# Two sets of semaphores used in turn, in place of a barrier between the bodies of a loop

**Profiler page.** The page is one execution under the profiler, slowest core; times in us unless marked ns, Lnnn a source line. Parts: engine busy times, 40 slices in busy tenths (PEclk is TensorE's granted clock), DMA queues, the critical chain, the costliest instruction groups (busy, mean ns, idle before and its releaser), DMA issues. The chain is left out here.

```text
span 6766.8 us, 106263 instructions
## 1 busy us (share of the span) xinstructions
PE 5308.8 (78%) x40130; PEld 3631.9 (54%) x40130; DVE 4721.1 (70%) x7338; ACT 3918.8 (58%) x9287; POOL 301.6 (4%) x239
## 2 busy tenths in 40 slices
PE   5688787877778877878877878877878787788866
PEld 3455555555555555555555555555555555555544
DVE  2666678676677676677676777666786766777765
ACT  3456555656556565556565656565566565566553
POOL 0000000000000000000000000000000000000000
PEclk8688888898888898888898888898888888888977
DMA  1111111111111111111111111111111111111110
GB/s 62 54 48 46 50 41 45 54 47 48 48 40 48 56 45 51 43 41 52 55 45 45 44 45 52 49 46 50 41 46 54 48 48 48 39 49 56 45 49 12
DMA packets 132076, 318.28 MB, mean 47 GB/s; under 512 B 12576, under 2 KB 80312, under 8 KB 123216
## 3 DMA queue, kind: packets, MB, share of 16 engines
q1 hardware_dynamic: 131536, 310.76, 14.0%
HBM read 267.69 MB, written 42.99 MB: 46 GB/s over the span
## 5 line engine op out<-in xcount | busy, mean ns | idle before, releaser
L1318 DVE TENSOR_TENSOR_SCAN second<-second 128x1024 f32<-128x1024 f32 x512 | 1153.6, 2279 | 21.3 <-ACT second L995 17.7
L995 ACT ACTIVATE second<-second,anew 128x255 f32<-128x255 f32 x2048 | 855.9, 509 | 191.5 <-DMA second<-dt_rows 191.1
L1311 DVE TENSOR_TENSOR second<-second 128x1024 f32<-128x1024 f32 x512 | 611.2, 1214 | 430.5 <-DMA second<-dx_rows 423.9
L1323 DVE TENSOR_TENSOR second<-second 128x1024 f32<-128x1024 f32 x512 | 633.9, 1263 | 0.1
L635 PE MATMUL ybank<-second,sumi 128*32 128x256 f32 x4096 | 373.1, 441 | 282.8 <-DVE second L1323 274.9
L1024 ACT ACTIVATE third<-bank,xnm 128x256 f32<-128x256 f32 x1024 | 396.7, 482 | 169.8 <-DVE xnm L1367 165.0
L868 ACT ACTIVATE first<-bank,nmx 128x256 f32<-128x256 f32 x512 | 246.9, 482 | 337.1 <-DVE nmx L1155 331.2
L1292 DVE SCALAR_TENSOR_TENSOR second<-second,convw 128x256 f32<-128x256 f32 x384 | 160.6, 481 | 396.4 <-ACT second L829 394.2
L397 PE MATMUL bank<-ident,x 128*128 128x128 f32 x640 | 125.0, 342 | 369.7 <-issue 223.4
L1367 DVE TENSOR_REDUCE xnm<-bank 128x4 f32<-128x1024 f32 x256 | 309.0, 1218 | 66.1 <-PE bank L669 66.1
L1482 POOL TENSOR_TENSOR x<-x,pbr 128x512 f32<-128x512 f32 x32 | 100.0, 3124 | 5147.5 <-DVE x L1135 5147.5
(11 more groups left out here) (291 smaller groups left out, 11944.9 us busy)
## 6 DMA issues: line engine op xcount, KB each, us to landing
second<-dt_rows SPq DMA_DIRECT2D x128, 512.0 KB
second<-dx_rows SPq DMA_DIRECT2D x128, 512.0 KB
first<-in_wproj SPq DMA_DIRECT2D x32, 1024.0 KB, 4.9
first<-in_wcols SPq DMA_DIRECT2D x32, 1024.0 KB, 4.9
second<-bc_rows SPq DMA_DIRECT2D x256, 128.0 KB, 3.0
dt_rows<-second SPq DMA_DIRECT2D x128, 128.0 KB
dx_rows<-second SPq DMA_DIRECT2D x128, 128.0 KB
x<-in_x SPq DMA_DIRECT2D x33, 256.0 KB, 2.8
```

Of the source, the lines that this page charges most:

```text
L995: last = A(dA[u % 2][:, g, 1:T], dtR[ct % 2][:, g, 1:T], ACT.Exp, scale=anew[:, 4 * ct + g, ng:ng + 1])
L1311: TTn(hs[u % 2], dxR[ct % 2], brep[:, ng, :].unsqueeze(1).to_broadcast([P, 4, T]), ALU.mult).then_inc(sig("dBx_ready"), 1)
L1318: dve.tensor_tensor_scan(flat, dA[u % 2].rearrange("p g t -> p (g t)"), flat, 0.0, ALU.mult, ALU.add).then_inc(sig("scanned"), 1)
L1323: TTn(hs[u % 2], hs[u % 2], crep[:, u % NP, :].unsqueeze(1).to_broadcast([P, 4, T]), ALU.mult).then_inc(sig("hc_ready"), 1)
```

**Starting point.**

- time, median of 3 runs: 6760.84 us (6754.34 to 6761.83)
- the profiled execution's own time: 6768.47 us
- its span: 6766.8 us
- TensorE (PE) busy: 5308.8 us, 78%
- VectorE (DVE) busy: 4721.1 us, 70%
- ScalarE (ACT) busy: 3918.8 us, 58%
- GpSimd (POOL) busy: 301.6 us, 4%
- mean granted TensorE clock: 0.869 of full speed

**Computes.**

```python
x = _layernorm(x + L0_attn(x))            # causal attention, 16 heads of 32
x = _layernorm(x + L0_xattn(x, ctx, ctx)) # mLSTM, 8 heads
x = _layernorm(x + L0_ffn(x))             # routed columns, top 1 of 16
x = _layernorm(x + L1_attn(x))            # Mamba, 512 channels, 16 states
x = _layernorm(x + L1_xattn(ctx, ctx, x)) # cross attention, 16 heads
x = _layernorm(x + L1_ffn(x))             # mixture of depths: attention on half of the tokens
```

```python
xz = x @ in_proj_w.T                      # xi and z
xc = silu(conv4(xi) + conv_b)
dt_lo, Bp, Cp = split(xc @ x_proj_w.T)
dt = softplus(dt_lo @ dt_proj_w.T + dt_proj_b)
h = exp(dt * A) * h + dt * Bp * xc        # a scan over the tokens
y = (sum(h * Cp) + Dp * xc) * silu(z)
out = y @ out_proj_w.T
```

**Patch.** Each engine's program is changed in the same way; here it is TensorE's. All semaphores that a body uses exist twice (`phases[0]` and `phases[1]`), and bodies use them in turn. A step named "turn" stands in the middle of ORDER: there each engine drains and adds to `passed`, and SyncE clears the other set and opens the gate of the next body. The loop now holds two bodies. Where a buffer or a bank is written first in a body, the writer waits for its last reader on the semaphores of the preceding body (`was`, `past`). ORDER itself is another list: besides the new step, many steps stand elsewhere, among them the tail.

```diff
-    mamba_x attn0_x mamba_xi xattn_x mamba_z xattn_c mamba_conv attn0_q mamba_bc xattn_q mamba_dt mamba_sp attn0_k
+    mamba_x attn0_x xattn_x mamba_xi mamba_z xattn_c mamba_conv attn0_q mamba_bc xattn_q mamba_dt mamba_sp attn0_k
...
+    mamba_s6 mamba_s7 mamba_y1 mlstm_x mamba_m8 mamba_m9 mamba_u8 turn mlstm_gates mamba_u9 mamba_c8 xattn_t7
...
-    ffn0_m3 mamba_m15 mamba_u14 mamba_u15 mamba_c14 mamba_c15 mamba_s13 ffn0_out mamba_s14 mamba_y3 moe_ln ffn0_ln
-    mamba_s15 mamba_out ffn0_res mamba_ln
+    mamba_m15 mamba_s13 mamba_u14 mamba_u15 mamba_c14 mamba_c15 moe_t3 ffn0_out mamba_s14 mamba_y3 ffn0_ln moe_o0
+    moe_o1 ffn0_res mamba_s15 mamba_out moe_out moe_y mamba_ln moe_ln
...
             def open(self, pe, name):
                 i, _, before, _ = self.at[name]
                 if before:
-                    pe.wait_ge(bank_free[before[0]], before[1])
+                    pe.wait_ge(self.phase.free[before[0]], before[1])
+                elif self.past and self.past.last[i]:
+                    before = self.past.last[i]
+                    pe.wait_ge(self.past.phase.free[before[0]], before[1])
                 return banks[i]
...
-                def run(steps):
-                    ring = Ring(steps)
+                def run(steps, before, k):
+                    sig, was = phases[k], phases[1 - k]
+                    past = Ring(before, was)
+                    ring = Ring(steps, sig, past)
+                    pe.wait_ge(gate(k), 1)
+                    pe.drain()
...
+                        if s == "turn":
+                            pe.drain().then_inc(sig("passed"), 1)
...
                         elif s == "mamba_x":
+                            pe.wait_ge(was("xF_ready"), 6)
                             transposes("x3T", x3)
...
                         elif s == "xattn_x":
+                            pe.wait_ge(was("x4_ready"), 2)
...
-                with pe.Fori(2, NB) as b:
-                    run(ORDER)
-                    pe.drain().then_inc(arrived, 1)
-                    pe.wait_ge(go, b + 2)
+                with pe.Fori(3, NB - 1, 2):
+                    run(ORDER, ORDER, 1)
+                    run(ORDER, ORDER, 0)
...
+                        if s == "turn":                       # SyncE
+                            if "ffn0_m0" in before:
+                                sp.wait_ge(was("x0_ready"), 16)
+                            if "moe_ln" in before:
+                                sp.wait_ge(was("stored"), 16)
+                            sp.wait_ge(sig("passed"), 4)
+                            sp.sem_clear(was.all)
+                            sp.sem_inc(gate(1 - k), 1)
```

More of the change, by code:

```diff
@@ L20 @@
 MASKED = -float(2 ** 126)
+SIGNALS = """
+    x0_ready cF_ready c4_ready xF_ready x4_ready xB_ready x3b_ready stored
+    statsF statsM statsB rstdF rstdM rstdB inverse_a inverse_t attn0_max score_max
+    row_ready er_ready lnf norm_ready norm_inverse hsq_ready hrs_ready hnT_ready
+    wproj_ready wcols_ready route_act route_dve ffn_pool
+    xp_zeroed mamba_act mamba_dve bc_stored bc_loaded rows_stored
+    dt_loaded0 dt_loaded1 dx_loaded0 dx_loaded1 dA_ready dBx_ready scanned hc_ready y_summed y_taken yb_ready
+    xattn_base fexp_ready gate_dve
+    passed
+""".split()
 FILLS = {
@@ L119, in part @@
 def part(*stages):
-    return [s for s in ORDER if any(s in st for st in stages)]
+    return [s for s in ORDER if s == "turn" or any(s in st for st in stages)]
 def build(nc, a, out):
@@ L298, in build, with __init__, __call__, gate @@
         s_set = sem("set_up")
[L300 to L312, removed]
+        arrived = sem("arrived")
+        class Phase:
+            def __init__(self, k):
+                self.full = [sem(f"bank_full{i}_{k}") for i in range(NBANK)]
+                self.free = [sem(f"bank_free{i}_{k}") for i in range(NBANK)]
+                self.chain = {n: sem(f"{n}_done_{k}") for n in ("dve", "act", "pool")}
+                self.signals = {n: sem(f"{n}_{k}") for n in SIGNALS}
+                self.other_gate = sem(f"gate_{1 - k}")
+                self.all = range(self.full[0].num, self.other_gate.num + 1)
+                assert len(self.all) == 2 * NBANK + 4 + len(SIGNALS)
+            def __call__(self, name):
+                return self.signals[name]
+        phases = [Phase(0), Phase(1)]
+        def gate(k):
+            return phases[1 - k].other_gate
+        setup_act, setup_dve, setup_pool = (sem(f"setup_{n}") for n in ("act", "dve", "pool"))
         class Ring:
-            def __init__(self, steps):
+            def __init__(self, steps, phase, past=None):
                 self.at, filled, freed, nxt = {}, [0] * NBANK, [0] * NBANK, 0
+                self.phase, self.past = phase, past
                 last = [None] * NBANK
@@ L333, in __init__ @@
                         nxt = i + 1
+                self.last = last
             def open(self, pe, name):
@@ L378, in build @@
         NLOAD = len(W) + 6
-        def run_clear(sp):
-            sp.sem_clear(range(arrived.num, last_sem[0] + 1))
         with nc.Block() as block:
@@ L633, in run @@
                                 pe.wait_ge(sig("y_taken"), ct)
+                            elif ng == 0 and "mamba_y3" in before:
+                                pe.wait_ge(was("y_taken"), JI)
                             for g in range(4):
@@ L787, in _ @@
                 last.then_inc(s_set, 1)
[L788 to L804 removed]
+                run(part(FIRST), [], 0)
+                run(part(FIRST, SECOND), part(FIRST), 1)
+                run(ORDER, part(FIRST, SECOND), 0)
+                with pe.Fori(3, NB - 1, 2):
+                    run(ORDER, ORDER, 1)
+                    run(ORDER, ORDER, 0)
+                run(ORDER, ORDER, 1)
+                run(part(SECOND, THIRD), ORDER, 0)
+                run(part(THIRD), part(SECOND, THIRD), 1)
                 pe.drain().then_inc(arrived, 1)
@@ L809, in _, with run @@
                 A = act.activation
-                def run(steps):
-                    ring = Ring(steps)
-                    link = Chain(act, chain["act"])
+                def run(steps, before, k):
+                    sig, was = phases[k], phases[1 - k]
+                    past = Ring(before, was)
+                    ring = Ring(steps, sig, past)
+                    link = Chain(act, sig.chain["act"])
+                    act.wait_ge(gate(k), 1)
+                    act.drain()
                     def rstd(ag, ln, rs, eps, stats, ready):
@@ L846, in run @@
                     for s in steps:
-                        if s == "attn0_x":
+                        if s == "turn":
+                            act.drain().then_inc(sig("passed"), 1)
+                        elif s == "attn0_x":
+                            if "ffn0_c3" in before:
+                                past.made(act, "c3")
                             copy_out("x0T", xT[:, :, :])
                         elif s == "attn0_q":
+                            if "ffn0_out" in before:
+                                past.made(act, "y2")
                             for i in range(2):
@@ L1031, in run @@
                                 ring.made(act, "xO0")
+                            elif u == 0 and "moe_y" in before:
+                                past.made(act, "y5")
                             pair = ring.both(act, f"xTA{u}", f"xTB{u}")
@@ L1082, in _ @@
                 act.wait_ge(const_ready, 1)
-                A(anew[:, :, :], alog, ACT.Exp).then_inc(chain["act"], 1)
-                A(junk[0:NCOL, :], cemb, ACT.Square, accum_out=cst[:, 0:1]).then_inc(chain["act"], 1)
-                act.wait_ge(chain["act"], 2)
-                A(cst[:, 1:2], cst[:, 0:1], ACT.Sqrt).then_inc(chain["act"], 1)
+                A(anew[:, :, :], alog, ACT.Exp).then_inc(setup_act, 1)
+                A(junk[0:NCOL, :], cemb, ACT.Square, accum_out=cst[:, 0:1]).then_inc(setup_act, 1)
+                act.wait_ge(setup_act, 2)
+                A(cst[:, 1:2], cst[:, 0:1], ACT.Sqrt).then_inc(setup_act, 1)
                 act.preload_act_table_set(LOG_EXP)
-                act.wait_ge(go, 1)
-                run(part(FIRST))
-                act.drain().then_inc(arrived, 1)
-                act.wait_ge(go, 2)
-                act.drain()
-                run(part(FIRST, SECOND))
-                act.drain().then_inc(arrived, 1)
-                act.wait_ge(go, 3)
-                with act.Fori(2, NB) as b:
-                    run(ORDER)
-                    act.drain().then_inc(arrived, 1)
-                    act.wait_ge(go, b + 2)
-                run(part(SECOND, THIRD))
-                act.drain().then_inc(arrived, 1)
-                act.wait_ge(go, NB + 2)
-                act.drain()
-                run(part(THIRD))
+                run(part(FIRST), [], 0)
+                run(part(FIRST, SECOND), part(FIRST), 1)
+                run(ORDER, part(FIRST, SECOND), 0)
+                with act.Fori(3, NB - 1, 2):
```

(128 more changed lines are left out.)

210 lines of the change are left out of this document (124 added, 86 removed).

**Outcome.** Change in run time: +1.3%.

The changed kernel takes 6844.35 us (median of 4 runs, 6835.43 to 6848.11) against 6757.59 us for the kernel before: a ratio of 1.0127, with a 95% interval from 1.0109 to 1.0144. It is slower by 87 us, 2.8 us for each of 31 bodies.

A forecast was written before the change was run, and what follows sets the result against it. The prediction took a chain of single steps at the end of a body (x3T, xi, convolution, rest of Mamba's head) as the bound; 6.3 us saved for each of 31 bodies, 195 us, gave 6565 us, range 6455 to 6680.

The forecast's parts named there:

- The barrier's cost: Between bodies: without the barrier x3T starts at least 5.4 us earlier, counting in full, 167 us; 6.3 us a body taken.
- The new tail: End of a body: x3 written before the last scan and norms, hiding TensorE's head; at best 8.7 us a body, 270 us.
- The new list as neutral or better: Order of steps in a body: credited for writing x3 earlier; its other moves got no term in the sum.
- the case against it: Serial tail and other moves of the new list: 8 us longer a body against 5.4 gained, 6841 us; chance of slower 0.08.
- The jump: Start of a body: TensorE's late start looks like the fetch after the jump, remaining once in two bodies; no separate size.
- The rival that the semaphores cost something: Drains in the middle and at the start of a body: tenths of a us each; no chance of its own.

**Why the prediction was wrong.**

**The main cause of the outcome.** The change is two changes. Taking the barrier away saves time, and the reordered list of steps that came with it costs more. With the new semaphores and the old list the kernel took 6607.27 us, 146 us less than the 6752.98 us of the kernel before; with the barrier kept and the new list it took 7058.38 us, 305 us more. Put together they are 87 us slower; the two do not simply add, since with the new list the missing barrier is worth more, 214 us. Seen from the changed kernel, the list costs 237 us (6844.35 against 6607.27). Most of that has one place: TensorE's list has a step that must wait for VectorE ahead of steps that are ready, and with five steps put in another order there the changed kernel took 6691.77 us, 153 us less.

**The barrier's cost: right, and about of the size forecast.** The step of the prediction was that the chain from x3 (the sequence handed to Mamba) through TensorE and ScalarE to Mamba's convolution starts at least 5.4 us earlier in a body and counts in full; 6.3 us for each of 31 bodies were taken, 195 us. Measured are 146 us with the old list, 4.7 us a body, and 214 us with the new one (7058.38 to 6844.35), 6.9 us a body. VectorE's idle time ahead of the convolution fell from 12.7 to 8.0 us in the one case and from 15.3 to 7.1 us in the other. So the 5.4 us did not count in full in every body: with the old list the idle time fell by 6.3 us where no jump comes ahead, and by 2.9 us behind a jump. The new tail does leave more for TensorE to hide, as was forecast; but with the barrier it cost 2.6 us of its own, and without it ends only 0.9 us below the old list.

**The new list as neutral or better: this step failed.** The prediction gave the new list credit for writing x3 earlier, gave its other moves no term in the sum, and priced a loss only as the case against it (8 us a body, 6841 us, at a chance of 0.08, and in the serial tail above all). That this case against it came within 3 us of the measured time is in good part luck: it put the loss first of all in the tail, where most of it is not. The list costs 9.8 us a body with the barrier (305 us / 31) and 7.6 us without it, and most of that is not in the tail. It is some 120 us behind the convolution: on TensorE the matmuls that gather the chosen tokens (moe_pick), which wait for a permutation that VectorE works out by about a dozen short operations, had been put ahead of mLSTM's last products. TensorE took its steps in the list's order, so in the body shown it idled for 3.65 us with work at hand behind the wait; and then VectorE, which also kept to the list, idled for 5.6 us for the mLSTM product and 3.9 us for mLSTM's first output. Moving the one product ahead of moe_pick brought 68 us and moved much of the wait to the output (128.3 to 218.4 us in all ahead of mLSTM's two outputs); moving the output as well brought 153 us of the 237. VectorE's idle time in that stretch was 9.7 us a body before, 15.7 us after, and 10.3 us with these five steps in the other order. A further 40 us came back with the whole middle, 41 steps, in the old order; which of its other moves does that was not isolated.

**TensorE's clock.** It moved with the time: the mean granted clock was 0.869 before, 0.855 to 0.856 in the changed kernel and 0.883 to 0.887 with the old list and the new semaphores. It does not make the loss. In the stretch from 95 to 150 us behind the convolution it was 0.80 before and 0.83 in the changed kernel (means over 28 bodies), and moe_pick's matmuls took 441 ns each on average in both. VectorE's idle time outside that stretch and away from the head of the convolution was 34.5 to 35.1 us a body in all eight kernels, at mean clocks from 0.845 to 0.887. Whether the clock has a part in the last 40 us (0.855 to 0.860 with the five steps moved, 0.868 to 0.872 with the old middle) or in the 44 us below was not tested.

**Contention.** The 44 us by which the kernel with the old middle, but the new head and tail, stays above the one with the old list were not isolated by a run. In the traces VectorE is busy for 148.5 us a body in the one and for 147.4 us in the other, 1.1 x 31 = 34 us; its idle time in that stretch is 1.0 us longer and that ahead of the convolution 0.7 us shorter. Of the 1.1 us, 0.8 are the 13th of Mamba's 16 scans. In the changed kernel it starts while an addition of GpSimd's step ffn0_top is under way. VectorE and GpSimd there:

```profile
3413.21 4.32 POOL L1532 TENSOR_TENSOR x<-x,pbr 128x512 f32<-128x512 f32 x1 [152.42 <-DVE x L1185]
```

```profile
3416.38 3.30 DVE L1370 TENSOR_TENSOR_SCAN second<-second 128x1024 f32<-128x1024 f32 x1
3417.49 3.24 POOL L1536 TENSOR_TENSOR first<-x,lnbr 128x512 f32<-128x512 f32 x1
```

The scan takes 3.30 us in place of the 2.28 us of others. It ends (3419.68) 2.15 us after GpSimd's first addition does (3417.53), close to its own 2.28 us, as if it had only then begun; and GpSimd's second addition, which begins at 3417.49, ends 1.05 us after the scan, as if it had waited for it: an addition of that size takes 1.27 us alone. In the kernel before, the addition falls on a scan too, but there the scan starts first. It keeps its length, and the addition is the one that grows:

```profile
3396.22 2.29 DVE L1318 TENSOR_TENSOR_SCAN second<-second 128x1024 f32<-128x1024 f32 x1
3396.39 3.19 POOL L1482 TENSOR_TENSOR x<-x,pbr 128x512 f32<-128x512 f32 x1 [162.16 <-DVE x L1135]
```

The Trainium skill, "SBUF — State Buffer", section "SBUF: two separate sides", says that VectorE and GpSimd share one pair of ports under an exclusive lock, which goes for a whole instruction to whichever starts first, a GpSimd operation or a VectorE operation with two SBUF inputs beside a GpSimd one that reads SBUF, and that the other is blocked. The ends of these instructions agree with it to within 0.3 us.

**The jump: named, not priced.** The prediction said that TensorE's late start looks like the fetch after the loop's jump and that it remains in every second body, but put no time on it by itself. With the 28 bodies of the loop written out, the same list and the same semaphores took 6771.05 us, 73 us less, and the idle time ahead of the convolution was 5.0 to 5.3 us in all 28 bodies in place of 5.0 and 7.6 to 11 us by turns. No run shows the fetch itself. The Trainium skill, "Runtime: NRT & Kernel Launch", section "Instruction fetch mechanics", says that a taken branch whose target lies outside the prefetched window makes the engine wait until that page is fetched; the 4 us by which TensorE started behind GpSimd at the old barrier (3441.13 against 3437.14), and the 5.6 us for each of the 13 jumps (73 / 13), agree with it.

**The rival that the semaphores cost something.** The prediction took the drain in mid-body and the one at the start of a body at tenths of a us each, and gave SyncE's clearing and the waits across bodies no term. The old list with all of them has 34.7 us of idle time on VectorE a body, outside the stretch of the loss and the head of the convolution, against 34.9 us before, and 9.1 against 9.7 us in that stretch: no cost is to be seen.

**What to carry to other kernels.**

When a diff changes the synchronization and the order of the work together, price the two apart, and read the new order against the trace at every place where a step that waits for a long chain of short operations has moved ahead of a step that is ready: an engine that follows a fixed list turns that into its own idle time and then into that of the engines behind it. Here the order of five steps in a list of 176 was worth 153 us, about as much as the removed barrier (146 us with the old list). A loop's jump belongs in the sum as well: with the barrier gone each still cost 5.6 us, beside 5.0 us of idle time that stayed without it.

**What was not expected of the hardware.**

A sign of the jump's cost stands in the trace of the kernel before: the convolution comes 15.6 to 16.3 us behind the sum into x3b of the preceding body where the loop jumps back between them, and 12.4 and 11.9 us at the loop's entry and exit, where it does not. The bodies there lack one of the three stages, so this alone is no proof; at the entry of the kernel without jumps that is worth 1.9 us (8.8 against 10.7 us), at its exit nothing. With the loop written out, 5.6 us a jump were saved in the changed kernel. And one addition of 128 x 512 float32 on GpSimd took 4.22 us on average in the changed kernel, 3.12 us in the kernel before and 1.27 us with the old middle. The instruction is the same; what differs is which VectorE instruction it falls on:

```profile
L1532 POOL TENSOR_TENSOR x<-x,pbr 128x512 f32<-128x512 f32 x32 | 135.1, 4221 | 4985.0 <-DVE x L1185 4985.0
```

```profile
L1532 POOL TENSOR_TENSOR x<-x,pbr 128x512 f32<-128x512 f32 x32 | 40.6, 1268 | 4909.9 <-DVE x L1185 4909.9
```

The first line is of the changed kernel, the second of the one with the old middle.
